# Fifth stage's softplus as two logarithms in pairs of blocks, sixth stage's up-projection in fp16 halves

## The chip, the core and the metric

The kernel runs on one core of a Trainium2 chip. Its engines work side by side, each in its own program order, and wait for one another by semaphores: TensorE multiplies matrices into the eight banks of PSUM, VectorE and ScalarE work element by element (ScalarE by tables of functions that have to be loaded), GpSimd works element by element and sends rows by index, and 16 DMA engines move data for all of them; SyncE only issues transfers. The metric is the device time of one execution in microseconds, the median of several runs.

## What is computed

Two layers of a perceiver-like network on 512 tokens of width 512 (8 batches of 64), each with an attention over a context of 1601 rows a batch, a token mixer and a feed-forward part: six stages, A to F. Two are touched by the change.

The mixer of the second layer (stage E) is a selective state space model with 1024 channels and 16 states:

```python
delta = jax.nn.softplus(dt_raw @ W_dt + b_dt)
A = -jnp.exp(A_log)
dA = jnp.exp(delta[..., None] * A)
dBx = delta[..., None] * Bp[:, :, None, :] * xv[..., None]
_, h = jax.lax.associative_scan(comb, (dA, dBx), axis=1)
y = jnp.einsum('bldn,bln->bld', h, Cp) + xv * D
```

The feed-forward part of the second layer (stage F) is a mixture of 8 experts, two for each token:

```python
h = jnp.einsum('nh,ehd->end', xt, up_proj)
hidden = jax.nn.silu(h[..., :D]) * h[..., D:]
out_e = jnp.einsum('end,edh->enh', hidden, down_proj)
out = jnp.einsum('ne,enh->nh', gate, out_e)
```

## The kernel before

The whole network is one program for one core; every engine has its own function for each stage (`stage_e` and `stage_f` stand once under each engine), and the order inside is written out by hand. Banks of PSUM are passed on in rings: `ringS` is banks 4 to 7, filled by TensorE and emptied by ScalarE, `ringV` banks 0 to 3, emptied by VectorE. A `group` fills one bank and waits until the fill four before it has been emptied. `link` chains VectorE's instructions, each waiting for the one before.

**Stage E, softplus.** The 1024 channels are 8 blocks of 128 partitions by 512 tokens. TensorE makes the argument of each block (fp32, 32 rows deep), ScalarE copies it with its bias into `e_de` (L1404), VectorE takes -|z| as the minimum of z and -z (L2251), ScalarE the exponential u into `e_dx` (L1401) and then, after all eight, Ln(1+u) into `e_h` (L1410). VectorE's `softplus(c)` (L2256 to L2272) makes a polynomial of u in `e_hC`, which stands for the logarithm where u is below 1/64, picks one of the two, adds max(z, 0), multiplies by `e_xv`, and marks the block with `delta_made`. GpSimd waits for all eight marks (`delta_made` 8) before its first product.

Meanwhile TensorE spreads B and C, 16 states each, over all partitions by 32 small fp32 groups (64 rows deep, L459), and ScalarE copies each to SBUF (L1029 for `e_B`, `e_C`) in four rounds of 4 and 4, with `decays(j)` (L1422) between the rounds: 0 and 1 after the first, 2 after the second, 3 after the third, 4 and 5 after the last. A decay beyond the second waits for the scan two before it and for VectorE's product. Then 64 steps of two states run: GpSimd's product of delta x and B (`drive`, L1514), VectorE's scan (L2289), the product with C on VectorE (L2298) or in three steps of eight on GpSimd (`weigh_states`, L1525), and TensorE's sum over the states (L993).

**Stage F, the experts.** Tokens are sent by GpSimd into the DRAM tensor `moe_in`, sorted by expert in 15 tiles of 128 rows (`TILES_F`), 8 sends of 128 rows (L1552), read back by ScalarE's queue (`load_tiles`, L1270), and worked off one tile at a time. `THIRD` is the first tile's number. For each tile TensorE transposes its rows (`rows_turned`, L729), ScalarE copies them to `c_xg`, TensorE makes the up-projection in two banks (`products`, L744: 32 fp32 products of 128 by 128 by 128, two records each in the trace), ScalarE and VectorE make the hidden layer (L1444 to L1446, L2111, L2113), TensorE the down-projection (`down`, fp32, L459), ScalarE copies it out and stores it to `moe_out` (L1265). The order on TensorE is: up-projection of tile q+1, transposes of q+2, down-projection of q. SyncE loads the weights of each tile, 2 MB up (`up_load`) and 1 MB down (`down_load`) into two slots of `wbuf` (L2336); an up load waits until TensorE has finished the up-projection of two tiles before (L2341). The queue of SyncE is in order: up of q+3, down of q+2. After the last store GpSimd fetches the results (L1557).

`tiles`, on TensorE and on ScalarE, is shared with stage C, which has its own way of splitting weights into fp16 halves (`w2_upper`, L1301; the lower half on VectorE, L2030).

## Time and profile before

| | |
|---|---|
| time, median of 3 runs | 2365.83 us (2363.03 to 2368.55) |
| the profiled execution | 2364.83 us |
| its span, first to last instruction | 2363.0 us |
| mean granted TensorE clock | 0.916 of full speed |
| PE, PEld | 2032.1 us (86%), 1172.0 us (50%) |
| DVE, ACT, POOL | 1206.1 (51%), 895.9 (38%), 636.4 us (27%) |
| DMA | 291.98 MB, mean 124 GB/s |
| the up-projections of stages C and F (L744) | 277.6 us in 2368 records |
| GpSimd's products in stage E (L1514) | 148.8 us in 64 |

PE is TensorE's matmul, PEld its weight load, DVE is VectorE, ACT ScalarE, POOL GpSimd, SPq SyncE's queue. Times inside the execution are counted from the span's start. Stage E lies at some 1795 to 2136 us, stage F from there to the end. A busy share is a mean over stages with different limits, so the stretches and the chain of work have to be read stage by stage. Matmul records overlap: what one costs is read from the distance of their starts, not from its length.

### The profile page before, as it was taken

The page shows a single profiled execution, that of the slowest core. Times are in us where ns is not written, and L with a number is a line of the kernel's source. Part 1 is how long each engine was busy: PE and PEld are TensorE (multiplying, and loading weights), DVE is VectorE, ACT ScalarE, POOL GpSimd, SP SyncE. Part 2 cuts the span into 40 slices and gives each one's busy share as a digit, 9 for nine tenths or more (in the row PEclk, how much of TensorE's full clock was granted, in tenths as well). Part 3 has the DMA queues.
Part 4 walks back from the last instruction along what each step waited for, and adds up shares of the span by engine and source line. Part 5 has one row for each costly group of instructions (what it writes and reads, how often), then busy time and mean ns, then how long its engine had stood idle before and what let it go on. Part 6 is the DMA issues. An engine that isn't in the chain of part 4 may idle for free.

```text
span 2363.0 us, 28999 instructions
## 1 busy us (share of the span) xinstructions
PE 2032.1 (86%) x11576; PEld 1172.0 (50%) x11576; DVE 1206.1 (51%) x2348; ACT 895.9 (38%) x1512; POOL 636.4 (27%) x268
## 2 busy tenths in 40 slices
PE   7989898898989896869799699499998967775996
PEld 3545454555555554324477477244444323333884
DVE  4545454546455556975634344412314769993111
ACT  3445444535353543424156366111122533431221
POOL 3253534436261620000100100000001059991001
PEclk9999999999999998979799899799998668997998
DMA  7020211202020204011378488556930000006785
GB/s 281 1 84 1 84 44 42 78 7 85 1 84 1 60 1 178 0 71 72 142 285 356 162 315 339 230 191 221 341 147 7 0 0 0 0 1 224 303 307 193
DMA packets 77445, 291.98 MB, mean 124 GB/s; under 512 B 6528, under 2 KB 37504, under 8 KB 64304
## 3 DMA queue, kind: packets, MB, share of 16 engines
q1 hardware_dynamic: 64496, 262.35, 30.1%
q10 hardware_dynamic: 10256, 19.40, 2.3%
q0 software_dynamic: 2560, 8.39, 1.1%
q8 instruction: 92, 1.51, 0.3%
q14 instruction: 41, 0.34, 0.0%
HBM read 275.18 MB, written 18.87 MB: 124 GB/s over the span
## 4 chain that ended last, share of the span: by engine, by line
PE 62%; DVE 10%; issue 7%; POOL 7%; ACT 7%; DMA 5%; SPq 1%; POOLq 0%; ACTq 0%; DVEq 0%
PE ps L459 34%; PE ps L744 11%; ACT arena L1099 3%; PE ps L881 3%; DMA wbuf<-in_ctxT 2%; PE ps L537 2%; PE ps L549 2%; PE ps L844 2%; POOL arena L1514 2%; PE ps L701 2%; POOL arena L1525 2%; POOL arena L1473 2%; DVE arena L1685 1%; PE ps L565 1%; DVE wbuf L1685 1%
## 5 line engine op out<-in xcount | busy, mean ns | idle before, releaser
L459 PE MATMUL ps<-arena,wbuf 128*128 128x400 f16 (+2 forms) x1792 | 393.6, 372 | 11.4 <-issue 6.8
L459 PE MATMUL ps<-wbuf,arena 128*128 128x512 f16 (+2 forms) x1400 | 348.4, 404 | 5.2 <-DVE arena L1685 4.5
L459 PEld LDWEIGHTS ps<-arena,wbuf 128*128 128x128 f16 (+1 forms) x1792 | 192.2, 111 | 192.6 <-issue 88.8
L744 PEld LDWEIGHTS ps<-arena,wbuf 128*128 128x128 f32 x2368 | 276.5, 196 | 16.4 <-issue 13.8
L744 PE MATMUL ps<-arena,wbuf 128*128 128x128 f32 x2368 | 277.6, 279 | 5.8 <-issue 5.8
L1473 POOL TENSOR_TENSOR arena<-arena,cols 128x1601 f32<-128x1601 f32 x64 | 181.5, 2858 | 354.0 <-DVE small L1722 353.4
L1685 DVE SCALAR_TENSOR_TENSOR arena<-ps,arena 128x512 f16<-128x512 f32 (+2 forms) x236 | 140.2, 631 | 225.2 <-ACT arena L1052 225.2
L459 PEld LDWEIGHTS ps<-wbuf,arena 128*128 128x128 f16 (+2 forms) x1400 | 147.4, 109 | 182.8 <-issue 40.7
L1685 DVE SCALAR_TENSOR_TENSOR wbuf<-ps,wbuf 128x400 f16<-128x400 f32 (+3 forms) x256 | 137.8, 576 | 172.6 <-ACT wbuf L1052 171.9
L1029 ACT ACTIVATE arena<-ps 128x512 f32<-128x512 f32 x134 | 84.2, 640 | 334.8 <-PE ps L459 169.7
L1052 ACT ACTIVATE wbuf<-ps 128x400 f16<-128x400 f32 (+3 forms) x256 | 120.9, 510 | 196.8 <-PE ps L459 195.4
L459 PE MATMUL ps<-arena 128*128 128x512 f16 (+3 forms) x736 | 182.3, 405 | 9.1 <-DVE arena L1830 6.8
L1052 ACT ACTIVATE arena<-ps 128x512 f16<-128x512 f32 (+2 forms) x236 | 117.9, 550 | 182.7 <-PE ps L459 182.6
L993 PE MATMUL ps<-arena,cols 128*128 128x512 f32 x256 | 132.7, 668 | 43.8 <-POOL arena L1525 35.2
L1514 POOL TENSOR_TENSOR arena<-arena,wbuf 128x1024 f32<-128x1024 f32 x64 | 148.8, 2354 | 66.3 <-DVE arena L2272 63.2
L549 PE MATMUL ps<-cols,arena 128*128 128x128 f32 (+1 forms) x832 | 119.1, 299 | 50.4 <-ACT arena L1099 49.8
L1557 POOL DMA_INDIRECT arena<-moe_out,arena x16 | 16.6, 1036 | 498.9 <-DMA moe_out<-arena 495.0
L2030 DVE SCALAR_TENSOR_TENSOR arena<-wbuf,arena 128x2048 f16<-128x2048 f32 x42 | 94.2, 2287 | 110.3 <-ACT arena L1301 110.3
L1715 DVE CUSTOM_DVE_ANT_0 arena<-ps,arena 128x400 f32<-128x400 f32 (+1 forms) x256 | 134.0, 569 | 11.5 <-PE ps L537 11.5
L549 PEld LDWEIGHTS ps<-cols,arena 128*128 128x128 f32 (+1 forms) x832 | 104.5, 155 | 71.3 <-ACT arena L1099 59.4
L1422 ACT ACTIVATE ps<-arena,small 128x512 f32<-128x512 f32 x128 | 83.1, 682 | 136.0 <-DVE arena L2298 117.3
L459 PEld LDWEIGHTS ps<-arena 128*128 128x128 f16 (+3 forms) x736 | 76.5, 106 | 108.0 <-issue 18.0
(286 smaller groups left out, 2792.2 us busy)
## 6 DMA issues: line engine op xcount, KB each, us to landing
wbuf<-in_wC SPq DMA_DIRECT2D x20, 2052.0 KB, 7.5
wbuf<-in_wC SPq DMA_DIRECT2D x20, 2048.0 KB, 12.4
wbuf<-in_wF SPq DMA_DIRECT2D x15, 2048.0 KB, 7.9
wbuf<-in_ctx SPq DMA_DIRECT2D x48, 512.0 KB, 7.3
arena<-in_ctxT SPq DMA_DIRECT2D x24, 800.0 KB, 6.9
wbuf<-in_wF SPq DMA_DIRECT2D x15, 1024.0 KB, 8.1
wbuf<-in_wB SPq DMA_DIRECT2D x12, 1024.0 KB, 8.8
wbuf<-in_ctxT SPq DMA_DIRECT2D x14, 800.0 KB, 8.2
```

The source lines that it names most:

```text
L459: mm = nc.tensor.matmul(out(bank), a, b, start=(k == 0), stop=(k == len(pairs) - 1))
L549: mm = nc.tensor.transpose(ps[0:n, bank, P * j:P * (j + 1)], a_S[:, p % 2, P * kt:P * kt + n], ident)
L744: mm = nc.tensor.matmul(ps[:, bank, P * f:P * (f + 1)], up[:, c, P * o:P * (o + 1)], c_xg[:, c, :], start=(c == 0), stop=(c == C - 1))
L993: mm = nc.tensor.matmul(ps[:, Y_BANK, :], ident, e_hC[:, 2 * (j % 4) + n, :], start=(m == 0 and n == 0), stop=(m == STEPS - 1 and n == 1))
L1029: ringS.empty(nc.scalar.activation(out, part(bank), func, **kw))
L1052: nc.scalar.activation(out, part(bank), ACT.Copy, scale=scale).then_inc(hi_made, 1)
L1422: ins = nc.scalar.activation(ps[:, 2 * (j % 2) + n, :], e_de[:, c, :], ACT.Exp, scale=e_negA[:, a:a + 1])
L1473: nc.gpsimd.tensor_tensor(a_bias[:, p % 2, :], a_dist, col("slopes")[:, p:p + 1].broadcast_to([P, S2]), ALU.mult).then_inc(bias_made[p % 2 ...
L1514: nc.gpsimd.tensor_tensor(e_h[:, 2 * (j % 4):2 * (j % 4) + 2, :], dx, e_rows_of("B", j).rearrange("p (n k) -> p n k", n=2), ALU.mult).then ...
L1685: V.scalar_tensor_tensor(out=lo, in0=part(bank), scalar=scale, in1=hi, op0=ALU.mult, op1=ALU.subtract).then_inc(ring.emptied, 1)
L1715: ringV.empty(V.tensor_tensor_reduce(a_S[:, r, lo:hi], ps[:, bank, 0:hi - lo], a_bias[:, r, lo:hi], 1.0, -3e38, ALU.add, ALU.max, a_mx[:, ...
L2030: V.scalar_tensor_tensor(out=flat(halves[1])[:, cut], in0=w[:, cut], scalar=W_UP, in1=flat(halves[0])[:, cut], op0=ALU.mult, op1=ALU.subtr ...
```

## The change

In stage E the absolute value moves to ScalarE (Abs) and its sign into the scale of the exponential. VectorE cuts u in two: max(u, 1/64) into `e_dA`, min(u, 1/64) in `e_dx`. Ln(1+max) - Ln(1+1/64) is the part above the cut; the part below is a quadratic in the other, made of a Square on ScalarE, an addition and a product on VectorE. All of it runs on pairs of blocks (1024 columns), the wait of GpSimd is for one pair after another, and `e_h` is no longer used by softplus.

In stage F the weights of the up-projection and the turned rows are split in an upper half (fp16, ScalarE) and a lower half (the rest, fp16, VectorE); TensorE makes upper by upper, upper by lower and lower by upper, 96 products for 32. The weights are scaled by `W_UP` ahead of the split and the results scaled back. The split weights have two buffers of their own, so an up load waits for the split of the tile two before, no longer for TensorE; SyncE issues one more up load ahead of the tiles, and up loads go four tiles ahead.

The diff, cut to its core:

```diff
+        f_w1 = [hi_lo(v, C) for v in (arena[:, 0:2 * NT * D], flat(c_back))]
+        f_x16 = hi_lo(flat(c_hid16_all)[:, 0:C * P], C)
...
                 def products(q):
-                    k = slot_of(q)
-                    pe.wait_ge(up_in[k], loads_before(q))
+                    pairs = up(q)
                     pe.wait_ge(ringS.emptied, fill_at["rows", q])
-                    up = wbuf[:, k, 0:4096].rearrange("p (c n) -> p c n", c=C)
                     for half_of in range(2):
                         bank = ringS.claim(pe)
                         for f in range(4):
                             o = 4 * half_of + f
-                            for c in range(C):
-                                mm = nc.tensor.matmul(ps[:, bank, P * f:P * (f + 1)], up[:, c, P * o:P * (o + 1)],
-                                                      c_xg[:, c, :], start=(c == 0), stop=(c == C - 1))
+                            for n, (w, rows_of) in enumerate(pairs):
+                                mm = nc.tensor.matmul(ps[:, bank, P * f:P * (f + 1)], w[:, P * o:P * (o + 1)], rows_of,
+                                                      start=(n == 0), stop=(n == len(pairs) - 1))
                         ringS.fill(mm)
...
+                    j = q - THIRD
+                    pe.wait_ge(w1_split, 2 * (j + 1))
+                    pe.wait_ge(x_split, j + 1)
+                    w1 = f_w1[j % 2]
+                    return [(w1[m][:, c, :], f_x16[n][:, c, :]) for c in range(C) for m, n in ((0, 0), (0, 1), (1, 0))]
+                tiles(THIRD, TILES_F, up, down, lambda: None)
...
+                    if x16:
+                        x16()
...
-                def small_exp(c):
-                    act.wait_ge(dt_arg, c + 1)
-                    nc.scalar.activation(e_dx[:, c, :], flat(e_dA)[:, N * c:N * (c + 1)], ACT.Exp).then_inc(dt_exp, 1)
-                for c in range(8):
-                    from_bank(e_de[:, c, :], whole, ACT.Identity, bias=col("b_dt")[:, c:c + 1])
-                    if c:
-                        small_exp(c - 1)
-                small_exp(7)
-                for c in range(8):
-                    act.wait_ge(dt_exp, c + 1)
-                    nc.scalar.activation(flat(e_h)[:, N * c:N * (c + 1)], e_dx[:, c, :], ACT.Ln, bias=1.0).then_inc(dt_ln, 1)
+                def small_exp(p):
+                    act.wait_ge(dt_arg, p + 1)
+                    nc.scalar.activation(e_pair(e_dx, p), e_pair(e_dA, p), ACT.Exp, scale=-1.0).then_inc(dt_exp, 1)
+                for p in range(4):
+                    for c in (2 * p, 2 * p + 1):
+                        from_bank(e_de[:, c, :], whole, ACT.Identity, bias=col("b_dt")[:, c:c + 1])
+                    if p:
+                        small_exp(p - 1)
+                    act.wait_ge(ringS.emptied, takes.n)
+                    nc.scalar.activation(e_pair(e_dA, p), e_pair(e_de, p), ACT.Abs).then_inc(dt_arg, 1)
+                small_exp(3)
                 act.wait_ge(neg_a, 2)
+                nc.scalar.activation(e_ln_cut, e_cut, ACT.Ln, bias=1.0)
+                for p in range(4):
+                    act.wait_ge(dt_cut, p + 1)
+                    nc.scalar.activation(e_pair(e_hC, p), e_pair(e_dx, p), ACT.Square, scale=SQ_SCALE, bias=e_sq_bias)
+                    nc.scalar.activation(e_pair(e_dA, p), e_pair(e_dA, p), ACT.Ln, bias=1.0).then_inc(dt_ln, 1)
...
-                        act.wait_ge(delta_made, c + 1)
+                        act.wait_ge(delta_made, c // 2 + 1)
...
-                    nc.scalar.activation(flat(c_h1), ps[:, bank, :], ACT.Copy)
-                    ringS.empty(nc.scalar.activation(flat(c_e), ps[:, bank, :], ACT.Sigmoid))
-                    from_bank(flat(c_h2), whole, ACT.Copy)
-                tiles(2 * TILES_C, TILES_F, hidden, 1.0, lambda q: None)
+                    nc.scalar.activation(flat(c_h1), ps[:, bank, :], ACT.Copy, scale=1 / W_UP)
+                    ringS.empty(nc.scalar.activation(flat(c_e), ps[:, bank, :], ACT.Sigmoid, scale=1 / W_UP))
+                    from_bank(flat(c_h2), whole, ACT.Copy, scale=1 / W_UP)
+                def w1_upper(q):
+                    if q >= THIRD + TILES_F:
+                        return
+                    k = slot_of(q)
+                    act.wait_ge(up_in[k], loads_before(q))
+                    for m in range(2):
+                        nc.scalar.activation(f_w1[(q - THIRD) % 2][0][:, 2 * m:2 * m + 2, :],
+                                             wbuf[:, k, 2048 * m:2048 * (m + 1)].rearrange("p (c n) -> p c n", c=2),
+                                             ACT.Copy, scale=W_UP).then_inc(w1_hi, 1)
+                turned_yet = [0]
+                def x_upper():
+                    act.wait_ge(ringS.filled, takes.n + 1)
+                    if turned_yet[0]:
+                        act.wait_ge(x_split, turned_yet[0])
+                    bank = ringS.banks[takes.n % 4]
+                    nc.scalar.activation(f_x16[0], ps[:, bank, :].rearrange("p (c n) -> p c n", c=C), ACT.Copy)
+                    turned_yet[0] += 1
+                w1_upper(THIRD)
+                w1_upper(THIRD + 1)
+                tiles(THIRD, TILES_F, hidden, 1.0, lambda q: w1_upper(q + 3), x16=x_upper, begun=lambda: w1_upper(THIRD + 2))
...
+                    if j < 4:
+                        pool.wait_ge(delta_made, j + 1)
...
-                pool.wait_ge(delta_made, 8)
...
-                for q in range(2 * TILES_C, THIRD + TILES_F):
-                    hidden(q)
+                end = THIRD + TILES_F
+                def w1_lower(q):
+                    if q >= end:
+                        return
+                    j, k = q - THIRD, slot_of(q)
+                    for m in range(2):
+                        dve.wait_ge(w1_hi, 2 * j + m + 1)
+                        hi, lo = (v[:, 2 * m:2 * m + 2, :] for v in f_w1[j % 2])
+                        V.scalar_tensor_tensor(out=lo, in0=wbuf[:, k, 2048 * m:2048 * (m + 1)].rearrange("p (c n) -> p c n", c=2),
+                                               scalar=W_UP, in1=hi, op0=ALU.mult, op1=ALU.subtract).then_inc(w1_split, 1)
+                def x_lower(q):
+                    if q >= end:
+                        return
+                    dve.wait_ge(ringS.emptied, fill_at["rows", q])
+                    V.tensor_tensor(f_x16[1], c_xg, f_x16[0], ALU.subtract).then_inc(x_split, 1)
+                w1_lower(THIRD)
+                w1_lower(THIRD + 1)
+                x_lower(THIRD)
+                hidden(THIRD)
+                x_lower(THIRD + 1)
+                w1_lower(THIRD + 2)
+                for q in range(THIRD, end):
+                    if q + 1 < end:
+                        hidden(q + 1)
+                    x_lower(q + 2)
+                    w1_lower(q + 3)
...
                 dve.wait_ge(xv_made, 8)
-                for c in range(8):
-                    dve.wait_ge(ringS.emptied, marks["dt"] - 8 + c + 1)
-                    z = e_de[:, c, :]
-                    V.scalar_tensor_tensor(out=flat(e_dA)[:, N * c:N * (c + 1)], in0=z, scalar=-1.0, in1=z, op0=ALU.mult,
-                                           op1=ALU.min).then_inc(dt_arg, 1)
-                def softplus(c):
-                    z, u = e_de[:, c, :], e_dx[:, c, :]
-                    ln, q = (flat(v)[:, N * c:N * (c + 1)] for v in (e_h, e_hC))
-                    dve.wait_ge(dt_exp, c + 1)
-                    link(V.tensor_scalar(q, u, -0.25, 1 / 3, ALU.mult, ALU.add))
-                    link(V.tensor_tensor(q, q, u, ALU.mult))
-                    link(V.scalar_tensor_tensor(out=q, in0=q, scalar=-0.5, in1=u, op0=ALU.add, op1=ALU.mult))
-                    link(V.scalar_tensor_tensor(out=q, in0=q, scalar=1.0, in1=u, op0=ALU.add, op1=ALU.mult))
-                    chain.done(V.scalar_tensor_tensor(out=q, in0=u, scalar=1 / 64, in1=q, op0=ALU.is_lt, op1=ALU.mult))
-                    dve.wait_ge(dt_ln, c + 1)
-                    link(V.scalar_tensor_tensor(out=ln, in0=u, scalar=1 / 64, in1=ln, op0=ALU.is_ge, op1=ALU.mult))
-                    link(V.tensor_tensor(ln, ln, q, ALU.add))
+                def cut(p):
+                    dve.wait_ge(dt_exp, p + 1)
+                    V.tensor_scalar(e_pair(e_dA, p), e_pair(e_dx, p), CUT, None, ALU.max)
+                    V.tensor_scalar(e_pair(e_dx, p), e_pair(e_dx, p), CUT, None, ALU.min).then_inc(dt_cut, 1)
+                def softplus(p):
+                    z, u, ln, q = (e_pair(v, p) for v in (e_de, e_dx, e_dA, e_hC))
+                    dve.wait_ge(dt_ln, p + 1)
+                    link(V.scalar_tensor_tensor(out=q, in0=q, scalar=SQ_ADD, in1=u, op0=ALU.add, op1=ALU.mult))
+                    link(V.scalar_tensor_tensor(out=ln, in0=ln, scalar=e_ln_cut, in1=q, op0=ALU.subtract, op1=ALU.add))
                     link(V.scalar_tensor_tensor(out=z, in0=z, scalar=0.0, in1=ln, op0=ALU.max, op1=ALU.add))
-                    link(V.tensor_tensor(u, z, e_xv[:, c, :], ALU.mult))
+                    link(V.tensor_tensor(u, z, e_pair(e_xv, p), ALU.mult))
                     V.memset(z.rearrange("p (b s) -> p b s", s=S)[:, :, 0:1], 1e28).then_inc(delta_made, 1)
-                for c in range(8):
-                    softplus(c)
+                for p in range(4):
+                    cut(p)
+                for p in range(4):
+                    softplus(p)
...
-                if q - 2 >= (0 if q < THIRD else THIRD):
+                if q >= THIRD + 2:
+                    sp.wait_ge(w1_split, 2 * (q - THIRD - 1))
+                elif 2 <= q < THIRD:
                     sp.wait_ge(ringS.filled, fill_at["up", q - 2])
...
                 up(THIRD + 2)
+                up(THIRD + 3)
                 sp.wait_ge(tiles_known, (2 if "C" in stages else 0) + 1)
                 for q in range(THIRD, THIRD + TILES_F):
-                    if q + 3 < THIRD + TILES_F:
-                        up(q + 3)
+                    if q + 4 < THIRD + TILES_F:
+                        up(q + 4)
...
```

## Rows read from the trace of the kernel before

**Rows 1.** The page: share of the chain that ended last, by engine.
```profile
PE 62%; DVE 10%; issue 7%; POOL 7%; ACT 7%; DMA 5%; SPq 1%; POOLq 0%; ACTq 0%; DVEq 0%
```

**Rows 2.** Order of time, VectorE in stage E (start us, us, engine, line, operation, shapes, count).
```profile
1852.97 0.42 DVE L2261 TENSOR_SCALAR arena<-arena 128x512 f32<-128x512 f32 x1
1859.12 0.41 DVE L2261 TENSOR_SCALAR arena<-arena 128x512 f32<-128x512 f32 x1
1902.17 0.07 DVE L2272 MEMSET arena<- 128x8 f32 x1
```

**Rows 3.** Order of time, ScalarE and TensorE in stage E.
```profile
1853.73 1.28 ACT L1410 ACT_TABLE_LOAD   x1
1859.20 2.03 ACT L1029 ACTIVATE wbuf<-ps 128x512 f32<-128x512 f32 x4
1859.83 27.67 PE L459 MATMUL ps<-arena,cols 64*128 64x512 f32 x32 [1.50 <-ACT wbuf L1029]
1908.34 1.30 ACT L1422 ACTIVATE ps<-arena,small 128x512 f32<-128x512 f32 x2 [27.03 <-DVE arena L2298]
1910.21 20.84 PE L459 MATMUL ps<-arena,cols 64*128 64x512 f32 x24 [22.71 <-ACT wbuf L1029]
```

**Rows 4.** Busy time by stretch, stage E (stretch, length, busy by engine, clock, DMA share, GB/s).
```profile
1853.00:1902.00 49.00, 32.99 (x39) 12.15 (x37) 46.74 (x80) 18.78 (x31) 0.00 (x0) 0.50 0.00 0
1887.50:1910.20 22.70, 0.00 (x0) 0.00 (x0) 19.46 (x28) 1.86 (x4) 7.88 (x4) 0.50 0.00 0
1958.00:2110.00 152.00, 115.84 (x229) 46.70 (x228) 145.00 (x83) 62.11 (x96) 150.76 (x67) 0.90 0.00 0
```

**Rows 5.** Busy time by stretch, the steady part of stage F.
```profile
2192.00:2334.00 142.00, 142.00 (x981) 117.36 (x980) 17.99 (x26) 35.34 (x64) 0.00 (x0) 1.00 0.79 298
```

**Rows 6.** Chain of work in stage F, one round (start us, us, what).
```profile
2195.18 7.14 PE ps L744 x64
2202.32 0.44 PE ps L729 x4
2202.76 3.44 PE ps L459 x8
```

**Rows 7.** Groups by line: VectorE (busy us, mean ns of one).
```profile
L2298 DVE TENSOR_TENSOR arena<-ps,hn 128x1024 f32<-128x1024 f32 x24 | 29.4, 1224 | 0.8
```

**Rows 8.** Groups by line: copy and difference of a weight half, 512-wide product.
```profile
L1301 ACT ACTIVATE arena<-wbuf 128x2048 f16<-128x2048 f32 x42 | 77.7, 1902 | 7.3 <-ACT arena L1029 7.3
L2030 DVE SCALAR_TENSOR_TENSOR arena<-wbuf,arena 128x2048 f16<-128x2048 f32 x42 | 94.2, 2287 | 110.3 <-ACT arena L1301 110.3
L2113 DVE TENSOR_TENSOR arena<-arena 128x512 f32<-128x512 f32 x15 | 10.4, 691 | 34.7 <-ACT arena L1029 34.7
```

**Rows 9.** Order of time, TensorE in stage A: first pair and what follows the thirteenth.
```profile
194.40 0.22 PE L565 MATMUL ps<-arena 128*128 128x128 f16 x1
195.50 2.20 PE L459 MATMUL ps<-arena,wbuf 128*128 128x400 f16 x12
```

**Rows 10.** Groups by line: weight load of 128 columns in fp16.
```profile
L565 PEld LDWEIGHTS ps<-arena 128*128 128x128 f16 x384 | 33.0, 98 | 8.1 <-DVE wbuf L1685 5.3 <-DVE arena L1685 1.9 <-issue 0.2
```

**Rows 11.** Busy time by stretch, weight loads at the start of stage F.
```profile
2140.00:2145.00 5.00, 4.22 (x29) 3.82 (x27) 3.13 (x7) 0.00 (x0) 0.00 (x0) 0.69 0.96 407
```

**Rows 12.** Order of time, VectorE's last instruction ahead of the tiles.
```profile
2157.41 0.17 DVE L2001 TENSOR_SCALAR arena<-arena 128x7 int32<-128x7 f32 x1
```

**Rows 13.** Chain of work: sends and first read in F, last fetch in C and F.
```profile
2166.29 2.71 DMA moe_in<-hn,arena
2169.02 2.66 DMA arena<-moe_in
1501.71 7.83 DMA arena<-moe_out,arena
2354.03 3.77 DMA arena<-moe_out,arena
```

**Rows 14.** Instructions on moe_out: time to landing of its transfers.
```profile
DMA to landing us min/median/max: 2.0/7.1/9.1
```

More of the change, by code:

```diff
@@ L257, in perceiver_kernel @@
         c_b2 = ar.take(D)
-        c_hid16 = [hi_lo(ar.take(8 * P), 8) for _ in range(2)]
+        c_hid16_all = ar.take(2 * 8 * P, 2)
+        c_hid16 = [hi_lo(c_hid16_all[:, k, :], 8) for k in range(2)]
         c_xt = arena[:, ar.at:ar.at + TILES_F * D].rearrange("p (t n) -> p t n", t=TILES_F)
@@ L718, in ranks, with tiles @@
                 ring.fill(mm)
-            def tiles(q0, n_tiles, down, early):
+            def tiles(q0, n_tiles, up, down, early):
                 def rows_turned(q):
@@ L796, in stage_c @@
                 all_emptied(ringS)
-                tiles(0, TILES_C, down, lambda: bias_rows(1))
-                tiles(TILES_C, TILES_C, down, lambda: None)
+                tiles(0, TILES_C, up, down, lambda: bias_rows(1))
+                tiles(TILES_C, TILES_C, up, down, lambda: None)
             def stage_f():
@@ L1251, in gate_exps, with tiles @@
                                          accum_out=c_sum[:, i:i + 1]).then_inc(gate_exp, 1)
-            def tiles(q0, n_tiles, hidden, scale, after, first=None):
+            def tiles(q0, n_tiles, hidden, scale, after, first=None, x16=None, begun=None):
                 def rows_turned():
+                    if x16:
+                        x16()
                     from_bank(c_xg, lambda k: ps[:, k, :].rearrange("p (c n) -> p c n", c=C), ACT.Copy)
@@ L1282, in tiles @@
                 rows_turned()
+                if begun:
+                    begun()
                 end = q0 + n_tiles
```

17 lines of the change are left out of this document (15 added, 2 removed).

## Prediction

> **What bounds the kernel now.** I read the chain of work first: matmuls are most of it [rows 1], but the edit touches two stages alone, so what counts is which wait ends last in each. Then I read the stretches with their granted clock, the order of time inside them, and the groups by line for prices.
>
> Stage E, softplus. VectorE runs eight blocks one after the other, ten instructions each; the block that opens at 1852.97 is followed by the next at 1859.12, 6.15 us, and the last mark falls at 1902.17 [rows 2]. GpSimd starts only then; VectorE's first scan, its product and ScalarE's third decay follow at 1908.34 [rows 3]. Meanwhile ScalarE, which works strictly in order, stands before that decay, and TensorE, which spreads the 32 rows of B and C over the partitions, has its four banks full and does nothing for 22.7 us, 1887.5 to 1910.2 [rows 4]. Around the gap it makes 16 rows in 27.67 us and 12 in 20.84 us, 1.73 us a row at a granted clock of 0.50, the lower level, 1.2 GHz [rows 3, 4]. Only with the last row's copy at 1931.1 can the later decays go on. After that the scan loop is GpSimd's: 150.76 us busy of 152.00 [rows 4]. So stage E is bound by VectorE until 1902, by TensorE's rows until 1931, then by GpSimd.
>
> Stage F, 15 tiles. TensorE is busy without a break from 2192 to 2334 at clock 1.00 [rows 5]. One round is 7.14 us up-projection (32 fp32 products, 64 records), 0.44 transposes, 3.44 down-projection: 11.02 us [rows 6]. ScalarE is busy 35.34 and VectorE 17.99 of those 142 us, the DMA engines 0.79 at 298 GB/s [rows 5].
>
> **The change, stage E.** Removed: those ten VectorE instructions a block and the minimum ahead of the exponential. Added on ScalarE: 4 Abs and 4 Square over 1024 columns and one tiny Ln; 8 Exp and 8 Ln become 4 and 4 of double width. On VectorE a pair costs two cuts and four instructions of 128x1024 with the mark. A 1024-wide two-input operation takes 1.22 us [rows 7]; with 0.04 for the link, four and the mark make 5.15 us. ScalarE gets through eight 512-wide Ln between the end of its table load, 1855.0, and 1859.20, 0.52 us each [rows 3]. Twice the columns cost 0.43 more, an estimate from a copy of 2048 at 1.90 against one of 512 at 0.6: 0.95 us.
>
> ScalarE: before, its copies and exponentials end at 1853.73, where the table for Ln is loaded [rows 3]. Four Abs add 3.8, their waits on their own results 0.2, and four wide Exp in place of eight save 0.36: 1857.4. Then the load 1.28, the tiny Ln 0.3, four times Square and Ln, 1.9: 1866.6. Before, row copies began at 1859.20 [rows 3]; now they begin 7.4 us later. Its new waits for VectorE's cut stand ahead of these copies, and TensorE's banks hang on them; with each cut done a pair earlier they should cost nothing. VectorE: the first dt_ln comes at 1860.8, four pairs at 5.15 end at 1881.4, 20.8 us earlier. Cuts (0.42 a block before, some 1.5 us a pair) fit between the exponentials.
>
> What is late next: TensorE's rows. It resumes at 1859.83+7.4 = 1867.3; ScalarE's third decay needs scan 0 and its product. Before, 6.2 us lay between the last mark and this decay, with GpSimd's first product in it (150.76 us for 67, 2.25 each [rows 4]), which is now made earlier; 3.9 remain, so 1885.3. Yet ScalarE reaches it only after row 16, 1867.3+12x1.73+0.6 = 1888.7. So the 22.7 us gap closes altogether, and the chain is 28 rows from 1867.3: end at 1915.8 against 1931.07 before. **Stage E: -15.3 us** (22.7 less 7.4), not the 20.8 that VectorE saves; the rest stays hidden. GpSimd, let in pair by pair, runs its first products under softplus; behind its four new waits stand only its own products, and its steady loop begins from the same state, earlier. Bounds: at worst ScalarE pays a table load of 1.28 for each change between Square and Ln, seven more, 9.0 us; at best the clock rises in the unbroken stretch of rows. I take neither: 27.67 us of unbroken rows at 0.50 speak against a rise.
>
> **The change, stage F, per tile.** Removed: 32 fp32 products. Added: 96 fp16 ones of 128 columns; on ScalarE two 128x2048 copies (1.90 each) and one 512-wide (0.6); on VectorE two 128x2048 differences (2.29 each) and one 512-wide (0.69) [rows 8]. An fp16 product of 128 columns never runs alone in this trace; stage A alternates 128 and 64 columns with fresh weights each: 13 pairs from 194.40 to 195.50, 84.6 ns a pair, 56.4 ns for 128 by columns [rows 9]. 96 x 56.4 = 5.41 us instead of 7.14, so TensorE's round is 9.29. Below, half a pair, 42.3 ns, is what a load and a product took on average; above, the whole pair, 84.6, or a weight load's own duration, 98 ns [rows 10]. I take 56.4: weight loads and matmuls overlap there.
>
> The relay that can hold TensorE: after the down-projection of tile q ends, ScalarE copies its rows and issues the store (0.6 and 0.33, with waits 1.04), makes the upper halves of the first two chunks of tile q+3 (1.92), VectorE two differences (4.50), two products of the hidden layer (1.42) and the lower half of x (0.70): with hand-overs L = 9.7 us until the up-projection of q+3 may start. Its natural place is 9.29 after. As each round anchors the next but one, the round becomes (9.29+9.7)/2 = 9.5 us. DMA: 3.15 MB of weights and 0.26 of store in 9.5 us are 359 GB/s; the engines reached 407 GB/s in one stretch [rows 11]. On the sync queue an up load now waits for VectorE's split instead of TensorE, with the down load of two tiles earlier queued behind it; both keep more than a round of slack, so I cost them at nothing. If that cover were gone, 3.41 MB at 340 GB/s, which 298 GB/s at a share of 0.79 would be at 0.90 [rows 5], is 10.0 us a round.
>
> The start. The sync queue's third up load waited for TensorE; now it waits for VectorE's split of tile 0, and the fourth for that of tile 1. VectorE is free at 2157.58 [rows 12]; two differences later, 2162.1, a 2 MB load goes out, the second at 2166.6. GpSimd's eight sends of 256 KB are issued until 2167 and the last lands at 2169.0; the first tile is read back in 2.66 us [rows 13]. A 256 KB store lands in 2.0 us alone, 7.1 in the median beside weight loads [rows 14], and the last fetch of stage C took 7.83 us beside them against 3.77 in stage F without [rows 13]: small transfers make way. From 2163.9, 4.19 MB of weights and four sends, 1.05 MB, at 407 GB/s [rows 11] need 12.9 us: 2176.8, **+7.8 us**. Bounds 0 (sends go first) and +10.3 (all weights at 407 GB/s). I take 7.8, as the store's row is the nearest.
>
> The Trainium skill ("DMA: Bandwidth & Descriptors", Queues, rings and completion order) says that each engine goes round-robin between the queue rows it has work for, a whole packet at a time. By that rule a queue with larger packets takes the larger share, and the stores' 2.0 against 7.1 us agree [rows 14]; the delay would lie near the upper bound.
>
> Then x must be split before the first products: ScalarE's upper half 0.6 and VectorE's difference 0.69, +1.25 us with the overlap; the products gain 1.73. For the second tile ScalarE's hidden copy 0.6 stands ahead of the relay too; copy, upper half, copy and difference are 2.5 us where 1.2 lay between transposes and products, +1.35, and its products gain 1.73. Thirteen rounds follow: ten at -1.52, the last three, which have no split behind them, at -1.73: -20.4. The tail is as it was. **Stage F**: 7.8+1.25-1.73+1.35-1.73-20.4 = **-13.5 us**.
>
> **Sum.** -15.3-13.5 = -28.8. The profiled execution took 2364.83 us around its span of 2363.0; so 2336.0. The median of the runs, 2365.83, is 1.0 above it: 2337.0.
>
> **The rivals.**
> (a) Sends aren't held back: 7.8 less, 2329. For it: sends at one in 1.27 us use half of the bandwidth. Against: [rows 13, 14].
> (b) ScalarE changes tables between Square and Ln: 9.0 more, 2346. It does load for Ln straight after Exp [rows 3]; no row shows where Square is.
> (c) The round is longer than 9.5: the relay or the DMA sets it. At 10.1, +7 over eleven rounds, 2344; its price is 11 us for each us. For it: L already exceeds TensorE's round.
> (d) Slower: the weight load isn't hidden behind a matmul of only 128 columns. Fixed parts cost 7.8+1.25+1.35 = 10.4, stage E gives 15.3; so the change turns slower once 15 x (96p-7140 ns) passes 4.9 us: p above 77.8 ns. At 98 ns [rows 10] the products take 9.41 us, 34 us more in all: 2395. Against: 42 ns per product, loads included, in the pairs [rows 9].
> (e) The rows of stage E run at the upper level, 2.4 GHz: 12 rows at 0.87 end 12.3 us after VectorE's release at 1885.3 with its decays still inside, 18 us less, 2319. Against: clock 0.50 in the unbroken stretch.
> That the change doesn't do what it says, here that softplus ends early and nothing follows: the row chain would then have to start 22 us late; nothing shows that.
>
> In the Trainium skill, "TensorE: Matmul & The Clock Gate", Back-to-back issue gap, a sustained stream of weight load and matmul is given at about 81 ns for 128 columns, which speaks against this change. By an estimate from that figure the products would take 7.8 us, longer than the fp32 ones, and the kernel would end near 2370, as in (d). The pairs at 84.6 ns for two products contradict it here, so it moves the chance of (d) only to 4 in 100.
>
> **How the numbers follow.** Forecast 0.45, (a) 0.17, (b) 0.10, (c) 0.18, (e) 0.04, (d) 0.04, no change by mishaps that add up 0.02. About 0.2% (4.7 us) is what a measurement of this kernel can tell from none. Faster 0.94, same 0.02, slower 0.04. The range takes in (a), (b) and (c) with their spread: 2324 to 2350.
>
> **What would show it.** VectorE's last softplus mark near 20 us earlier than 1902.17, TensorE's row stretch unbroken and its end 15 us earlier; two table loads, not nine. In F: up-projection 5.4 us, round 9.5, TensorE idle 0.2 us before it, released by VectorE's x difference; last send landing near 2177-15.3 = 2162 with weight loads beside it. Wrong it would be by a product time above 60 ns, a round that waits for a load, or a gap left before ScalarE's third decay.

## The result, and the profile after

| | before | after |
|---|---|---|
| time, median | 2366.18 us (2363.03 to 2368.55, 4 runs) | 2341.64 us (2341.36 to 2345.66, 4 runs) |
| ratio | | 0.9901, 95% interval 0.9884 to 0.9918 |
| profiled execution, its span | 2364.83, 2363.0 us | 2341.4, 2339.6 us |
| mean granted clock | 0.916 | 0.915 |
| PE | 2032.1 us (86%) x11576 | 2008.3 us (86%) x12056 |
| DVE, ACT, POOL | 1206.1, 895.9, 636.4 us | 1260.3, 963.8, 642.2 us |

The kernel is 24.5 us faster; 28.8 were forecast (2337 us, range 2324 to 2350). The page's chain of work, share by engine, to be held against [rows 1]:

```profile
PE 62%; DVE 9%; POOL 8%; ACT 8%; DMA 6%; issue 5%; SPq 1%; POOLq 0%; ACTq 0%; DVEq 0%
```

No share moved by more than 2 points, and VectorE and ScalarE are busy 54 and 68 us longer; neither tells where the 24.5 us went. Two landmarks inside each trace do: stage E is taken from ScalarE's first copy of a dt bank to the start of the 22 products of the stage's final projection, stage F from there to the end of the span. Without any edit ahead of stage E that first copy falls anywhere from 1840.8 to 1847.8 us in the traces of this study, so absolute times must not be compared.

| us | E | end of B and C rows, from the first dt copy | F |
|---|---|---|---|
| before | 283.5 | 88.3 | 236.7 |
| after | 267.7 | 72.4 | 231.1 |
| measured change | -15.8 | -15.9 | -5.6 |
| forecast | -15.3 | -15.3 | -13.5 |

The other 2.0 us of the spans' 23.4 lie ahead of the first landmark, where no edit works: they are scatter from one execution to the next.

**Stage E.** Order of time after, TensorE and ScalarE, against [rows 3]; the first row is the first dt copy, the landmark:

```profile
1840.76 0.69 ACT L1052 ACTIVATE arena<-ps,cols 128x512 f32<-128x512 f32 x1 [1.21 <-PE ps L469]
...
1849.31 7.19 PE L469 MATMUL ps<-arena,cols 64*128 64x512 f32 x8
...
1855.05 1.28 ACT L1439 ACT_TABLE_LOAD   x1
1856.35 0.20 ACT L1439 ACTIVATE small<-small 128x1 f32<-128x1 f32 x1
1856.46 1.13 ACT L1442 ACTIVATE arena<-arena,small 128x1024 f32<-128x1024 f32 x1
1857.49 1.04 ACT L1443 ACTIVATE arena<-arena 128x1024 f32<-128x1024 f32 x1
1858.44 1.13 ACT L1442 ACTIVATE arena<-arena,small 128x1024 f32<-128x1024 f32 x1
...
1864.40 2.02 ACT L1052 ACTIVATE wbuf<-ps 128x512 f32<-128x512 f32 x4
...
1865.03 48.15 PE L469 MATMUL ps<-arena,cols 64*128 64x512 f32 x56 [8.53 <-ACT wbuf L1052]
...
1888.66 1.30 ACT L1454 ACTIVATE ps<-arena,small 128x512 f32<-128x512 f32 x2 [2.15 <-DVE arena L2378]
```

The gap of 22.7 us in TensorE is gone: 28 rows (56 records) run without a break from 1865.03 to 1913.18, 1.72 us each. Ln (L1443) follows Square (L1442), and the next Square follows that Ln, with no table load between. Busy time by stretch, against [rows 4] (stretch, length, busy by engine, clock, DMA share, GB/s):

```profile
1844.00:1885.00 41.00, 32.47 (x39) 12.14 (x38) 30.95 (x28) 32.40 (x43) 9.28 (x3) 0.50 0.00 0
1865.10:1913.10 48.00, 48.00 (x56) 18.40 (x56) 32.08 (x21) 23.16 (x39) 20.91 (x8) 0.50 0.00 0
```

TensorE is busy 48.00 of 48.00 us and still granted 0.50, the lower level.

**Stage F.** Busy time by stretch, in this order: the router's products (the small products that choose each token's experts), GpSimd's sends, the second tile, and the steady part, to be held against [rows 5]:

```profile
2125.50:2133.00 7.50, 7.00 (x32) 6.90 (x32) 0.90 (x5) 0.00 (x0) 0.00 (x0) 0.50 0.32 130
2142.90:2152.90 10.00, 0.00 (x0) 0.00 (x0) 9.07 (x6) 0.27 (x1) 8.72 (x5) 0.50 0.59 207
2178.00:2188.00 10.00, 8.01 (x105) 7.80 (x104) 7.03 (x6) 6.61 (x8) 0.00 (x0) 0.83 0.10 25
2188.00:2311.00 123.00, 121.26 (x1401) 93.33 (x1400) 78.75 (x63) 84.50 (x102) 0.00 (x0) 1.00 0.86 326
```

Chain of work after, from the sends to the third round, against [rows 6] and [rows 13]:

```profile
2144.24 2.02 POOL moe_in L1609
...
2153.15 0.97 POOL moe_in L1609
...
2155.70 8.56 DMA moe_in<-hn,arena
2164.29 2.76 DMA arena<-moe_in
...
2170.15 7.85 PE ps L752 x96
...
2180.43 7.18 PE ps L752 x96
2187.61 0.44 PE ps L739 x4
2188.05 3.44 PE ps L469 x8
2191.49 5.41 PE ps L752 x96
2196.89 0.44 PE ps L739 x4
2197.33 3.44 PE ps L469 x8
2200.77 0.29 issue
2201.06 5.56 PE ps L752 x96
...
2210.50 5.41 PE ps L752 x96
```

Three things are to be seen. The steady round works as forecast: 5.41 us for 96 products, rounds of 9.29 and 9.73 us in turn; in the longer one TensorE is idle for 0.29 us first, and its products take 5.56. The start does not: four sends take 1.9 to 2.0 us where all took about 0.97, and the last lands after 8.56 us instead of 2.71. And TensorE's first tiles run below the steady speed (7.85 and 7.18 us for the same 96 products).

### The profile page after: what moved, and what is told of

It is laid out like the page before. It is cut to its first block, busy times and chain, and to the rows that moved or that the text cites. A ratio compares the mean times of both kernels' runs of the same rounds, so it can differ in the third digit from the quotient of the medians.

```text
span 2339.6 us, 30023 instructions
## 1 busy us (share of the span) xinstructions
PE 2008.3 (86%) x12056; PEld 1148.2 (49%) x12056; DVE 1260.3 (54%) x2335; ACT 963.8 (41%) x1558; POOL 642.2 (27%) x268
## 4 chain that ended last, share of the span: by engine, by line
PE 62%; DVE 9%; POOL 8%; ACT 8%; DMA 6%; issue 5%; SPq 1%; POOLq 0%; ACTq 0%; DVEq 0%
PE ps L469 36%; PE ps L752 10%; ACT arena L1122 3%; PE ps L904 2%; POOL arena L1572 2%; POOL arena L1583 2%; DMA wbuf<-in_ctxT 2%; PE ps L547 2%; PE ps L867 2%; PE ps L711 2%; DVE arena L1742 2%; POOL arena L1529 2%; PE ps L559 1%; PE ps L575 1%; DVE wbuf L1742 1%
## 5 line engine op out<-in xcount | busy, mean ns | idle before, releaser
L752 PE MATMUL ps<-arena,wbuf 128*128 128x128 f32 x1408 | 166.2, 280 | 4.3 <-issue 4.3
L752 PEld LDWEIGHTS ps<-arena,wbuf 128*128 128x128 f32 x1408 | 165.4, 197 | 8.1 <-issue 5.5
L559 PEld LDWEIGHTS ps<-cols,arena 128*128 128x128 f32 (+1 forms) x832 | 104.0, 155 | 71.3 <-ACT arena L1122 59.4
```

The lines of the kernel that those rows point to most:

```text
L559: mm = nc.tensor.transpose(ps[0:n, bank, P * j:P * (j + 1)], a_S[:, p % 2, P * kt:P * kt + n], ident)
L752: mm = nc.tensor.matmul(ps[:, bank, P * f:P * (f + 1)], w[:, P * o:P * (o + 1)], rows_of, start=(n == 0), stop=(n == len(pairs) - 1))
```

## The experiments

Line numbers in profile rows are those of each kernel's own text, so the same instruction moves by a few lines. E and F are the landmarks' stretches.

### One part alone

**e1** is the kernel before with the change of stage E alone, **e2** with that of stage F alone; their diffs are the two halves of the one above.

> The kernel before with the edits of stage E alone. Theory: the two parts are independent, and the traces put stage E at -15.8 us (from the first dt copy to the end of stage E), so the median is near 2350.4 and TensorE's rows run unbroken for 48 us. Rival: the router's products, 3.98 us before and 7.00 us after the change, are slowed by where stage E's end falls against TensorE's clock; then this kernel has them at 7 us too and lands near 2353.4.

> The kernel before with the edits of stage F alone. Theory: the start of stage F loses 3.9 us in GpSimd's sends and 5.9 us in the last send's landing, the first tiles gain little, and 13 rounds at 9.5 instead of 11.02 us give 19.7; with the router at 3.98 us as before the sum is -8.6, 2357.6. Rival: the router's 7.00 us belongs to this part (its new work on ScalarE and VectorE at that point), so 2360.6.

| | median us | ratio to before, 95% | E | F | router, 32 products |
|---|---|---|---|---|---|
| before | 2366.18 | | 283.5 | 236.7 | 3.98 |
| e1 | 2354.70 | 0.9948, 0.9931 to 0.9966 | 267.7 | 241.0 | 7.00 |
| e2 | 2355.93 | 0.9958, 0.9943 to 0.9973 | 282.4 | 230.2 | 6.99 |
| after | 2341.64 | 0.9901, 0.9884 to 0.9918 | 267.7 | 231.1 | 7.00 |

The two gains add up: 0.9948 x 0.9958 = 0.9906. Stage E has in e1 the length of after to 0.1 us, so it owes nothing to stage F's edit. But F is 4.3 us longer in e1, where nothing of it was changed: the router's products take 3.0 us more, and the first up-projection 10.01 us against 9.13 before. No instruction was added there; the granted clock at the router was 0.50 against 0.92 before. So e1's second expectation (the router at 7 us) came true, and its median, 2354.70, is 1.3 us above the 2353.4 named with it. e2 shows 6.99 at the router too, and yet its median lies below both of its expected times, 2357.6 and 2360.6.

**The unchanged kernels once more**, for a second trace of each.

> The kernel before once more, for a second trace. Four changed kernels, one of them with stage E untouched, have the router's 32 products at 7.0 us and a granted clock of 0.50, the only trace of before at 3.98 us. If the 3.0 us belong to no edit but to TensorE's clock in that execution, this trace can show 7.0 us as well; if they belong to the change, it shows 4.0 again.

> The changed kernel once more, for one look. Theory 1 (TensorE's clock at the router hangs on the execution, not on the edit): the 32 products of the router take another time than the 7.00 us of the first profile, somewhere between 3.98 and 7. Theory 2 (it follows from what the changed kernel does before them): 7.0 again. The rest as in the first profile: E 267.7, GpSimd's sends of 1.9 us, last landing near 8.5.

Before again: 2363.65 us, E 282.2, rows end at 88.3, F 238.0, router 5.86 us. After again: 2341.67 us, E 267.8, rows end at 72.4, F 229.6, router 7.00. In after's second trace the second tile's products take 5.56 us instead of 7.18, and that is its whole difference in F. So the two traces of before differ by 1.9 us at the router, and those of after by 1.6 at the second tile. At the router the traces fall into groups. With stage E as it was (before, before again, e2) it took 3.98, 5.86 and 6.99 us. With stage E as in after it took 7.00 in all eight traces (after twice, e1, e3 to e7), and with stage E changed once more (e9, below) 4.32. The loss at the router may thus be a consequence of the edit of stage E and not chance; no run isolates it.

### The start of stage F: two causes

**e3**: the kernel after, where SyncE's third and fourth up load wait until the first tile's rows are all in.

```diff
                 sp.dma_start(c_const, t["sel"]).then_inc(stage_w_in, 16)
+                sp.wait_ge(tiles_in[0], 16 * 3)
                 up(THIRD + 2)
                 up(THIRD + 3)
```

> The changed kernel, but the sync queue issues the third and fourth up load only when the first tile's rows are back from DRAM. Theory 1 (two causes): the last send lands 2.7 us after its issue again instead of 8.56, while four of GpSimd's sends stay at 1.9 us because VectorE's split runs beside them; -5.9 us, 2335.8. Theory 2 (the loads are the only cause): the sends go back to 0.97 us too, -9.7 us, 2332. Rival: the loads now come too late for the third tile and TensorE waits for them, so that less than 3 us is left of the gain.

Measured: 2338.55 us (2336.37 to 2339.92), ratio 0.9888 (0.9872 to 0.9905); F 224.7, 6.4 less than after. The medians differ by 3.1 us only, where 5.9 were expected, and the intervals overlap: what follows rests on the traces. Its chain:

```profile
2145.59 2.02 POOL moe_in L1609
...
2157.05 2.71 DMA moe_in<-hn,arena
2159.79 2.70 DMA arena<-moe_in
```

The last landing is back at 2.71 us, so the 5.85 us between 2.71 and 8.56 are the weight loads' doing (in the 8.5 us from 2155.70 all transfers of after together moved 391 GB/s; in e3's 2.70 us of landing 194). The six traces with the loads issued as in after have 8.43 to 8.56 us. The sends are as slow as in after, so that part has another cause.

**e7**: e6 (below) with the loads held as in e3, and the first tile's weights split earlier, while the router works; VectorE's differences of the second tile wait until all sends have landed. ScalarE's exponentials for the gates (`gate_exps`) move behind its copy of the first tile's weights.

```diff
                 norm()
-                gate_exps()
...
+                w1_lower(THIRD)
                 route(False)
...
-                w1_lower(THIRD)
+                dve.wait_ge(rows_sent, 16 * NT * 4)
                 w1_lower(THIRD + 1)
...
                 w1_upper(THIRD)
+                gate_exps()
                 w1_upper(THIRD + 1)
```

> As the kernel with the earlier relay, and around the sends: tile 0's weights are split while TensorE makes the router's products, tile 1's after the sends have landed, and the third and fourth up load go out when the first rows are back. Theory: both causes at the start of stage F go, GpSimd's sends are 0.97 us each (-3.9) and the last lands 2.7 us after its issue (-5.8), with the relay's -2.2 in all -11.9 us, 2329.7. Rival: the sends stay near 1.9 us, as VectorE is not what slows them (-8.0, 2333.6). Rival 2: VectorE's split delays the router's copies by as much as it saves.

Measured: 2331.23 us (2328.79 to 2332.32, 5 runs), ratio 0.9844 (0.9830 to 0.9857), 10.4 us below after where 11.9 were expected; F 218.3. Order of time on GpSimd, and then VectorE's row in after:

```profile
2146.63 1.03 POOL L1612 DMA_INDIRECT moe_in<-hn,arena  x1 [40.52 <-DVE arena L2056]
2147.97 1.00 POOL L1612 DMA_INDIRECT moe_in<-hn,arena  x1 [0.30 <-issue]
2149.27 0.97 POOL L1612 DMA_INDIRECT moe_in<-hn,arena  x1 [0.31 <-issue]
```

```profile
2143.11 8.89 DVE L2182 SCALAR_TENSOR_TENSOR arena<-wbuf,arena 128x2048 f16<-128x2048 f32 x4
```

All eight sends take 0.97 to 1.03 us. The slow ones were those started while VectorE made its four differences of 128x2048 in after (2143.11 to 2152.0 us); the send that starts just ahead of them, at 2142.91, takes 1.03 us, and the one at 2153.15 takes 0.97. ScalarE was busy for 0.27 us of that stretch, so it isn't ScalarE that slows them. From the start of F to the start of the last send it is 43.43 us (47.20 in after), then 2.72 to landing (8.56) and 2.57 for the read (2.76): 9.8 us less. Nearly all of the rest of F's 12.8 is e6's gain in the rounds, 2.8.

### The round

**e5** makes the relay ahead of each up-projection longer by two VectorE instructions of 128x512 (1.38 us), from the third tile on; their output is used by nothing.

```diff
                     dve.wait_ge(ringS.emptied, fill_at["rows", q])
+                    if q >= THIRD + 2:
+                        for at in (C * P, 2 * C * P):
+                            V.tensor_tensor(flat(c_hid16_all)[:, at:at + C * P], flat(c_xg), flat(c_xg), ALU.add)
                     V.tensor_tensor(f_x16[1], c_xg, f_x16[0], ALU.subtract).then_inc(x_split, 1)
```

**e6** makes it shorter: ScalarE makes the upper halves of the weights ahead of its copy of the down-projection's rows.

```diff
+                    if x16:
+                        after(q)
                     rows_out(q)
-                    after(q)
+                    if not x16:
+                        after(q)
```

> The changed kernel with two more VectorE additions of 128x512 (0.69 us each) ahead of the lower half of the rows, from the third tile on; their result is used by nothing. Theory: the relay from one down-projection's end over ScalarE and VectorE to the next but one up-projection sets the round at half of itself and TensorE's 9.29 us; 1.38 us more make it 10.2 us in the mean (9.29 and 11.1 in turns, or 10.2 each), about 7.6 us over eleven rounds, 2349. Rival 1: each round waits for all of it, 10.9 us, +15 us. Rival 2: the idle 0.3 us before every second up-projection is not from the relay (the clock, a bank or a load), and nothing changes.

> The changed kernel, but in stage F ScalarE makes the upper half of the tile three ahead before it copies the down-projection's rows out, right after the transposed rows. Theory: the relay now starts at the transposes instead of the down-projection's end, some 4.5 us earlier, so every round is TensorE's own 9.29 us and the five waits of 0.44 us go: -2.2 us, 2339.4. Rival: the copy of the rows comes later and holds TensorE's bank, or the up load is needed so much earlier that TensorE waits for it: rounds above 9.5 us.

Order of time on TensorE, e5, then e6:

```profile
2205.20 5.56 PE L752 MATMUL ps<-arena 128*128 128x128 f16 x96 [1.50 <-issue]
...
2214.48 5.57 PE L752 MATMUL ps<-arena 128*128 128x128 f16 x96
...
2225.43 5.56 PE L752 MATMUL ps<-arena 128*128 128x128 f16 x96 [1.50 <-issue]
```

```profile
2199.82 5.57 PE L752 MATMUL ps<-arena 128*128 128x128 f16 x96
...
2209.11 5.57 PE L752 MATMUL ps<-arena 128*128 128x128 f16 x96
...
2218.39 5.57 PE L752 MATMUL ps<-arena 128*128 128x128 f16 x96
```

In e5 two rounds take 20.23 us (2205.20 to 2225.43), 1.20 more than after's 19.03 (2191.32 to 2210.35 in the order of time): 0.60 a round for 1.38 us added to the relay, near the half that (9.29+L)/2 says. The idle stretch stands before every second up-projection only, 1.50 us instead of 0.29, since a relay that ends late starts the one after next late. e5: 2347.48 us, ratio 0.9912 (0.9897 to 0.9927), F 236.5; this is 5.8 us above after where 7.6 were expected. In e6 the idle time is gone, all rounds take 9.29: 2338.05 us, ratio 0.9876 (0.9859 to 0.9892), F 226.3. Of its 4.8 us against after's first trace, 2.8 are the rounds (13 x 0.215) and 1.6 the second tile's clock (5.56 for its products, as in after's second trace).

### What ends the row stretch of stage E

**e4**: GpSimd waits for all four pairs before its first product, as it did before the change.

```diff
-                    if j < 4:
-                        pool.wait_ge(delta_made, j + 1)
+                    if j == 0:
+                        pool.wait_ge(delta_made, 4)
```

> The changed kernel, but GpSimd waits for all four pairs of softplus before its first product, as it waited for all eight blocks before. Theory: VectorE's instructions of 3.25 us beside a product of GpSimd (1.23 us alone) are a collision of the two, so all are at 1.23 now and the last mark comes some 6 us earlier; but the rows on TensorE set the end and stay unbroken, so the time is the same within 1.5 us, 2341.6. Rival 1: the 3.25 us are not from GpSimd and stay. Rival 2: VectorE did set the end, and the time falls by over 2 us. Rival 3: the first scan now waits for GpSimd's first product and the time rises by 2.3 us.

Order of time in after, VectorE with GpSimd beside it, then the same of e4:

```profile
1864.92 1.28 DVE L2347 SCALAR_TENSOR_TENSOR arena<-arena,small 128x1024 f32<-128x1024 f32 x1
...
1865.60 2.82 POOL L1572 TENSOR_TENSOR arena<-arena,wbuf 128x1024 f32<-128x1024 f32 x1 [28.49 <-ACT wbuf L1052]
...
1866.24 3.25 DVE L2348 SCALAR_TENSOR_TENSOR arena<-arena 128x1024 f32<-128x1024 f32 x1
...
1870.99 3.23 POOL L1572 TENSOR_TENSOR arena<-arena,wbuf 128x1024 f32<-128x1024 f32 x1 [2.57 <-DVE arena L2350]
...
1872.05 3.25 DVE L2347 SCALAR_TENSOR_TENSOR arena<-arena,small 128x1024 f32<-128x1024 f32 x1
...
1884.97 0.07 DVE L2350 MEMSET arena<- 128x16 f32 x1
```

```profile
1874.94 1.28 DVE L2347 SCALAR_TENSOR_TENSOR arena<-arena,small 128x1024 f32<-128x1024 f32 x1
1876.26 1.22 DVE L2348 SCALAR_TENSOR_TENSOR arena<-arena 128x1024 f32<-128x1024 f32 x1
...
1883.92 0.07 DVE L2350 MEMSET arena<- 128x16 f32 x1
...
1884.08 9.24 POOL L1572 TENSOR_TENSOR arena<-arena,wbuf 128x1024 f32<-128x1024 f32 x4 [42.06 <-DVE arena L2350]
```

In after each GpSimd product that meets VectorE's pairs stretches one of VectorE's instructions from 1.23 to 3.25 us and takes 2.8 to 3.2 itself instead of 2.34; three such meetings push the last mark to 44.2 us after the first dt copy. In e4 it comes at 38.25 (1883.92 with that copy at 1845.67), 6 us earlier. And E is 267.7 us in both, the row stretch 48.15. The time is 2344.85 us, ratio 0.9911 (0.9894 to 0.9927), an interval that overlaps with after's. Its median is 3.2 us above after's, more than the 1.5 expected, but the trace has no loss in either stage (F 229.6); it has its first dt copy 4.9 us later than after, ahead of the edit. So VectorE's end is covered by TensorE's rows, and the collision costs nothing here.

**e9**: e7, with e4's wait, and ScalarE copying the first four B rows right after its last exponential and one C row after each pair's logarithm, so that TensorE's banks come free earlier.

```diff
                 small_exp(3)
+                for n in range(G):
+                    row_out(False, n)
                 act.wait_ge(neg_a, 2)
...
                     nc.scalar.activation(e_pair(e_dA, p), e_pair(e_dA, p), ACT.Ln, bias=1.0).then_inc(dt_ln, 1)
+                    row_out(True, p)
```

> The kernel of e7_split_around_sends with two edits in stage E. GpSimd waits for all four pairs of softplus marks before its first product, so that it no longer runs beside VectorE's pairs; and ScalarE copies the first four rows of B right after the last exponential and one row of C after each pair's logarithm, instead of all rows after the last logarithm. Theory (TensorE's 28 rows, held back until ScalarE frees the banks, set the end of the row stretch in the changed kernel): the rows restart some 9 us earlier, so the stretch is no longer one block; the third decay, which waits for VectorE's first scan (last mark near 40 us after the first dt copy, third decay near 44), becomes the late one, since only the rows up to the sixteenth can be made ahead of it. Rows end 3 to 4 us earlier than in the changed kernel (72.4 us after the first dt copy there, 69 here), stage E 264 us instead of 267.7, median near 2327.5. Rival 1: GpSimd's scan loop, which starts later by its wait, takes the gain back: E stays within 1 us of 267.7, median 2331. Rival 2: the spread copies delay VectorE's marks by more than 2 us and TensorE stands idle before the third decay for as long as it has gained: rows end at 72 us or later, E 268 or more, median 2332 or above.

Order of time, TensorE and ScalarE:

```profile
1852.76 21.33 PE L469 MATMUL ps<-arena,cols 64*128 64x512 f32 x24
1876.37 14.02 PE L469 MATMUL ps<-arena,cols 64*128 64x512 f32 x16 [2.28 <-ACT wbuf L1052]
...
1890.73 1.30 ACT L1465 ACTIVATE ps<-arena,small 128x512 f32<-128x512 f32 x2 [6.54 <-DVE arena L2391]
...
1892.60 20.84 PE L469 MATMUL ps<-arena,cols 64*128 64x512 f32 x24 [2.21 <-ACT wbuf L1052]
```

Measured: 2322.82 us (2318.87 to 2330.84, 5 runs), ratio 0.9824 (0.9804 to 0.9844); E 263.1, F 213.9. With the first dt copy at 1844.21 the rows end at 69.2 us (69 expected, 72.4 in after), and now TensorE does wait: ScalarE stands 6.54 us before the third decay, for VectorE. So in after the rows' own chain, from the moment at which ScalarE freed the banks, set the end, and with it begun earlier VectorE is next, 3.2 us on. The median is 4.7 us below the expected 2327.5: E gained 4.7 instead of 3.7, and F is 4.4 us shorter than e7's without an edit there, by 2.7 at the router (4.32 us) and 1.6 at the second tile (5.56). This part is the clock's. Of e9's two edits in stage E, e4 shows that GpSimd's wait alone gains nothing, so the gain is the earlier copies', alone or together with the wait.

## Why the prediction was right, and where it missed

**Stage E, right, by its steps.** Counted from the first dt copy (1842.78 in the trace of before): row copies were to begin at 23.8 and began at 23.6; TensorE was to resume at 24.5 and did at 24.3; ScalarE was to be ready for the third decay at 45.9 and was at 45.8; the rows were to end at 73.0 and ended at 72.4. The 1024-wide Ln was put at 0.95 and took 1.04, Square 1.13, the tiny Ln 0.20. E gained 15.8 against this trace of before, 14.5 against its second one: the row stretch is the same in both (88.3), and the scan loop behind it took 195.3 and 194.0 us.

**A step in it that missed and cost nothing.** VectorE's last mark was put at 38.6 us and fell at 44.2. Four instructions and the mark of a pair took 5.10 us where GpSimd was away (e4), near the 5.15 of the sum; the prediction let GpSimd's first products run under softplus and priced them at no cost to VectorE. Thus the third decay waited 2.15 us and started at 47.9. TensorE, up to four banks ahead, did not stop for it (the unbroken 48.15). The price of [rows 7] is of an instruction that reads one operand from PSUM.

**The round of stage F, right.** 96 products in 5.41 us are 56.4 ns each, as worked out from [rows 9]. The round was put at 9.5 us and is 9.505, by the halving that e5 tests. Thirteen rounds took 143.3 us before (13 x 11.02, [rows 6]) and 123.6 after, -19.7 where -20.4 was forecast. The loads never held it, at 326 GB/s and a share of 0.86. The split of x cost 1.22 (1.25) and 1.21 (1.35).

The Trainium skill ("TensorE: Matmul & The Clock Gate", Back-to-back issue gap) puts such a stream at about 81 ns for 128 columns. Here it is 56.4 ns at clock 1.00, weight loads included, and the measurement decides.

**What failed: the term "+7.8" for the start of stage F, and the second tile's "-1.73".** The first tile's rows came 13.2 us later than before, counted from the start of F, in four parts:

| from the start of F | before | after | more |
|---|---|---|---|
| to GpSimd's first send | 30.97 | 34.41 | 3.4, the router's clock 3.0 of it |
| first send to last send | 9.00 | 12.79 | 3.8, VectorE's differences beside the sends |
| last send to its landing | 2.71 | 8.56 | 5.9, weight loads beside it |
| read of the first tile | 2.66 | 2.76 | 0.1 |

The prediction had the right mechanism for the landing alone. It put the sends' end, by bandwidth, 10.5 us after the last one was started; it took 8.56. That the sends themselves would be slowed by what VectorE does beside them was in no term: 3.8 us. The other miss is TensorE's clock: 3.0 us at the router, and the second tile's products, in a stretch granted 0.83, gained 0.2 instead of 1.73. F in terms: 13.2+1.2-1.3+1.2-0.2-19.7 = -5.6, against -13.5. Of the 7.9 us between them the start has 5.4 (the parts above, with 5.9 for the landing where 7.8 stood: 3.4+3.8+0.1-1.9), the second tile's products 1.5, the first tile's 0.4, the rounds 0.7, and the split of x -0.2. The second tile's share is no property of the change: after's second trace has 5.56 us there and 1.5 us less in F. The router's share may be one, as said above.

**How near the number is, and luck.** The gain in the medians, 24.5 us, is nearer to the forecast 28.8 than what the traces lay on the two stages: 21.4 us between the first traces, 22.9 between the second ones. The rest lies ahead of both edits or between executions, and the prediction has no claim to it.

**The rivals.** (a), sends not held back: false, e3 shows 5.85 us of it. (b), a table load between Square and Ln: false, none between the load that starts at 1855.05 and the next at 1872.87, where the decays' exponentials begin. (c), a longer round: false, 9.505 us. (d), weight loads not hidden: false, 56.4 ns. (e), rows at the upper clock: false, 0.50.

The Trainium skill ("DMA: Bandwidth & Descriptors", Queues, rings and completion order) has each DMA engine take turns between its queue rows, a whole packet at a time; from this it would follow that a queue of larger packets takes the larger share. The landing of 8.56 us beside the loads and 2.71 without them agrees in direction; no run here varied the packets' size. By that rule the delay would have been near the prediction's upper bound of 10.3 us; the part of the measured delay that e3 lays on the loads is 5.85, so the measurement stays well below it.

## What to carry to other kernels

When a stage's bound is taken away, work out the start of what is next in line and not only the end of what is gone: the 21 us by which VectorE's softplus can end earlier (59.4 us after the first dt copy before, 38.3 in e4) were worth 15.8, because the next chain in line set the end. Work that moves to the start of a stage (here a split of weights) is to be laid beside what runs there on other engines and queues: loads held until the sends had landed, and the split made around them, gave 9.8 us back in the traces, and one swap in ScalarE's order took the last idle time from the round. A relay that each round hands to the one after next costs about half of what is added to it (0.60 us a round for 1.38 in e5); measure it by adding to it.

## What the runs showed of the hardware

- An instruction of VectorE with two operands in SBUF (128x1024 fp32, 1.23 us) takes 3.25 us when a GpSimd product of the same size runs beside it, and the product 2.8 to 3.2 us instead of 2.34. In the scan loop, where VectorE's product reads one operand from PSUM (1.22 to 1.23 us), the same product of GpSimd takes 2.34 us; that the operand's place makes the difference is not shown, as no run varies it.
- GpSimd's indirect sends take 1.87 to 2.03 us each when they start beside VectorE's differences of 128x2048 into fp16 and 0.96 to 1.03 without them.
- The last of eight sends of 256 KB lands in 2.71 to 2.73 us without weight loads beside it and in 8.43 to 8.56 with them.
- TensorE, 48.00 of 48.00 us busy with fp32 products of 64 rows deep, was granted 0.50 throughout, and these 56 took the same 48.15 us in every trace that has them in one stretch. The router's 32 products took 3.98, 4.32, 5.86 or 7.00 us in different traces, and the second tile's 96 products 5.56 or 7.18; what decides between them stays open.
